# A two-layer recurrent, attention and expert kernel on one core: head 2 loaded from another queue, 47 expert tiles in place of 48, and the gating of the second recurrence spread over the expert tiles

### What is the reference?

```python
x = L0_attn_x
xn = _layernorm(x, axis=-1)
s = _L0_attn_ref(xn, L0_attn_W)            # a gated recurrence over the tokens
g = _silu(_L0_ffn_ref(xn, ...))            # convolution, 16-head attention, 8 dense experts
x = x + s * g
xn = _layernorm(x, axis=-1)
s = _L1_attn_ref(xn, ...)                  # second recurrence, below
g = _silu(_L1_ffn_ref(xn, ...))            # 16 experts, each token in its best 2
x = x + s * g
```

```python
u, z = (uv[..., :INNER], uv[..., INNER:])  # uv = h @ W_in.T, h = scaled xn
u = _silu(u)
lam = jax.nn.sigmoid(u @ W_dt.T + b_dt)
s = lam_t * s + (1.0 - lam_t) * u_t        # step by step over the tokens
s = s * _silu(z)                           # gating
y = s @ W_out.T                            # output product; the result is xn + y
```

### What was edited?

1. The 12 loads of head 2 move from ACT to SP, behind SP's loads of head 1 and ahead of its first `place_maxima`.
2. NT is 47, the most tiles that can be filled: (2·2048 + 127·16) / 128, rounded down. The groups at the end become 2 and 1 tiles instead of 2, 1 and 1. A group's normalising stands in the loop for all but the last two groups.
3. POOL no longer multiplies `of_tile` or gates the first half. DVE does both.
4. The z activations get eight buffers of their own (`z_all`, in `big`), and ACT's waits for free buffers go. `te_cmp` and `xtT` move to other parts of `big`, so ACT's second four lam activations no longer wait for `te`.
5. On DVE, `te` goes behind `recur(0)` (`name_experts`), and `hot_w` behind the output products (`weigh_experts`).
6. Gating (`gate_states`) and taking of the products (`take_states`) move into DVE's tile loop, and the output products (`states_out`) into PE's, one chunk of 512 tokens per tile. PE's wait before the tiles no longer includes them.

The diff, cut to its core:

```diff
-NT = 16 * -(-((2 * N + (P - 1) * E1) // P) // 16)
...
+NT = (2 * N + (P - 1) * E1) // P
+GROUPS = [*(range(i, i + 4) for i in range(0, NT - 3, 4)), range(NT - 3, NT - 1), range(NT - 1, NT)]
...
+        z_all = big[:, 7 * N:9 * N].rearrange("p (i q) -> p i q", q=CH)
...
             load_keys(sp, 1, 1)
+            sp.wait_ge(q0_parts_out, 16 * PARTS)
+            load_queries(sp, 2, q2_in)
+            load_keys(sp, 2, 0)
+            load_keys(sp, 2, 1)
...
-            for k in range(2):
-                pool.wait_ge(far_set, k + 1)
-                nc.gpsimd.tensor_tensor(of_tile[k][:, :, 0:NT], of_tile[k][:, :, NT:2 * NT],
...
-            pool.wait_ge(lam_scan, 1)
-            for c in range(C):
-                pool.wait_ge(second_act, SECOND_ACT.n("Z", c))
-                nc.gpsimd.tensor_tensor(lam[0][:, c * CH:(c + 1) * CH], lam[0][:, c * CH:(c + 1) * CH], z_tmp[c],
...
-            act.wait_ge(q0_parts_out, 16 * PARTS)
-            load_queries(act, 2, q2_in)
-            load_keys(act, 2, 0)
-            load_keys(act, 2, 1)
...
-                    if j:
-                        act.wait_ge(te_set, 1)
...
+            for i in range(2 * C):
+                n = SECOND_MM.n("Z", i)
+                act.wait_ge(second_mm, n)
+                nc.scalar.activation(z_all[:, i, :], PS[:, bank_of(n), :], ACT.Silu).then_inc(second_act, 1)
...
-                dve.wait_ge(number_set, k + 1)
+                dve.wait_ge(far_set, k + 1)
+                ch.step(v.tensor_tensor(of_tile[k][:, :, 0:NT], of_tile[k][:, :, NT:2 * NT],
...
             recur(0)
+            name_experts()
             place_tokens()
             recur(1)
...
+            def gate_states(c):
+                dve.wait_ge(lam_scan, 2)
+                for j in range(2):
+                    dve.wait_ge(second_act, SECOND_ACT.n("Z", j * C + c))
+                    v.tensor_tensor(lam[j][:, c * CH:(c + 1) * CH], lam[j][:, c * CH:(c + 1) * CH], z_all[:, j * C + c, :],
+                                    ALU.mult).then_inc(gated, 1)
+
+            def take_states(c):
+                dve.wait_ge(second_mm, SECOND_MM.n("Y", c))
+                v.tensor_tensor(chunk(s1, c), PS[:, S1B, :].rearrange("p (t d) -> p t d", t=TC),
                                 chunk(xn2, c), ALU.add).then_inc(second_dve, 1)
...
             for n in range(NT):
+                if 3 <= n < 3 + C:
+                    take_states(n - 3)
                 if n + 1 < NT:
                     multiply(n + 1)
                 if n > 0:
                     take_output(n - 1)
+                if n < C:
+                    gate_states(n)
+                if n == 3 + C:
+                    weigh_experts()
...
+            def states_out(c):
+                pe.wait_ge(gated, 2 * (c + 1))
+                if c > 0:
+                    pe.wait_ge(second_dve, SECOND_DVE.n("Y", c - 1))
+                for i in range(TC):
+                    at = slice((c * TC + i) * P, (c * TC + i + 1) * P)
+                    for j in range(2):
+                        mm = pe.matmul(PS[:, S1B, i * P:(i + 1) * P], lam[j][:, at],
+                                       mat("wout")[:, j * P:(j + 1) * P], start=(j == 0), stop=(j == 1))
+                mm.then_inc(second_mm, 1)
...
             pe.wait_ge(second_act, SECOND_ACT.total)
-            pe.wait_ge(second_dve, SECOND_DVE.total)
...
                 if n > 0:
                     outputs(n - 1)
+                if 2 <= n < 2 + C:
+                    states_out(n - 2)
```

More of the change, by code:

```diff
@@ L967, in _ @@
                 for i, group in enumerate(GROUPS):
-                    if n == min(max(group[-1] + 2, NT - 2 if group[-1] >= NT - 6 else 0), NT - 1):
+                    if n == min(group[-1] + 2, NT - 1):
                         roots(i)
@@ L1262, in _, with name_experts @@
                                 far[:, k, :].unsqueeze(2).broadcast_to([P, T, NT]), ALU.is_equal).then_inc(far_set, 1)
[L1263 removed]
                 v.tensor_tensor(in_tile[:, k, :, :], row("iota").unsqueeze(1).broadcast_to([P, T, P]),
                                 near[:, k, :].unsqueeze(2).broadcast_to([P, T, P]), ALU.is_equal).then_inc(in_tile_set, 1)
[L1266 removed]
+                dve.wait_ge(far_set, k + 1)
+                ch.step(v.tensor_tensor(of_tile[k][:, :, 0:NT], of_tile[k][:, :, NT:2 * NT],
+                                        row("iota")[:, k * T + 1:(k + 1) * T + 1].unsqueeze(2).broadcast_to([P, T, NT]),
+                                        ALU.mult))
                 v.tensor_scalar(of_tile[k][:, :, NT:2 * NT], of_tile[k][:, :, NT:2 * NT], col("token"), None, ALU.mult)\
                     .then_inc(of_tile_set, 1)
[L1269 to L1279 removed]
+            def name_experts():
+                ch.step(v.tensor_tensor(te_cmp, row("iota")[:, 0:NT].unsqueeze(2).broadcast_to([P, NT, E1]),
+                                        end[:, :].unsqueeze(1).broadcast_to([P, NT, E1]), ALU.is_ge))
+                ch.step(v.tensor_reduce(te[:, :], te_cmp, AX.X, ALU.add))
+                ch.step(v.tensor_scalar(te[:, :], te[:, :], float(E1 - 1), None, ALU.min))
+                v.tensor_copy(te_i[:, :], te[0:1, :]).then_inc(te_set, 1)
             def recur(j):
@@ L1302, in _, with weigh_experts @@
             recur(0)
+            name_experts()
             place_tokens()
             recur(1)
-            dve.wait_ge(lam_scan, 2)
-            for c in range(C):
-                dve.wait_ge(second_act, SECOND_ACT.n("Z", C + c))
-                v.tensor_tensor(lam[1][:, c * CH:(c + 1) * CH], lam[1][:, c * CH:(c + 1) * CH], z_tmp[c],
-                                ALU.mult).then_inc(z1_used, 1)
-            for c in range(C):
-                n = SECOND_MM.n("Y", c)
-                dve.wait_ge(second_mm, n)
-                v.tensor_tensor(chunk(s1, c), PS[:, bank_of(n), :].rearrange("p (t d) -> p t d", t=TC),
-                                chunk(xn2, c), ALU.add).then_inc(second_dve, 1)
-            dve.wait_ge(second_dve, SECOND_DVE.n("Y"))
-            dve.nop().then_inc(s_gated, C)
+            def gate_states(c):
[7 more added lines that the diff above has]
+                v.tensor_tensor(chunk(s1, c), PS[:, S1B, :].rearrange("p (t d) -> p t d", t=TC),
+                                chunk(xn2, c), ALU.add).then_inc(second_dve, 1)
+            def weigh_experts():
+                dve.wait_ge(second_dve, SECOND_DVE.n("Y"))
+                for k in range(2):
+                    v.tensor_tensor(hot_w[:, :, k * E1:(k + 1) * E1], hot[:, k, :, :], over_e(wgt[:, k, :]), ALU.mult)\
+                        .then_inc(hot_w_set, 1)
+                dve.nop().then_inc(s_gated, C)
             def multiply(n):
@@ L1358, in _ @@
                     take_output(n - 1)
+                if n < C:
+                    gate_states(n)
+                if n == 3 + C:
+                    weigh_experts()
                 for i, group in enumerate(GROUPS):
-                    if n == group[-1] + 3 and i < len(GROUPS) - 4:
+                    if n == group[-1] + 3 and i < len(GROUPS) - 2:
                         finish_outputs(i)
-            finish_outputs(len(GROUPS) - 4)
             take_output(NT - 1)
-            for i in range(len(GROUPS) - 3, len(GROUPS)):
+            for i in range(len(GROUPS) - 2, len(GROUPS)):
                 finish_outputs(i)
@@ L1739, in _ @@
                     fill("Z", i, from_h(2 + j, c))
-            for c in range(C):
-                def mms(bank):
-                    for i in range(TC):
-                        at = slice((c * TC + i) * P, (c * TC + i + 1) * P)
-                        for j in range(2):
-                            last = pe.matmul(bank[:, i * P:(i + 1) * P], lam[j][:, at],
-                                             mat("wout")[:, j * P:(j + 1) * P], start=(j == 0), stop=(j == 1))
-                    return last
-                pe.wait_ge(z0_used, c + 1)
-                pe.wait_ge(z1_used, c + 1)
-                pe.wait_ge(second_act, SECOND_ACT.n("Z", c))
-                fill("Y", c, mms)
+            def states_out(c):
[8 more added lines that the diff above has]
+                mm.then_inc(second_mm, 1)
             def expert(n):
```

41 lines of the change are left out of this document (4 added, 37 removed).

### What did one profiled run look like?

One profiled execution on the slowest core, in us unless ns is written; L12 is line 12 of the kernel. 1 busy time (PEld: TensorE's weight loads), 2 busy tenths in 40 slices (PEclk: granted clock), 3 DMA queues, 4 the chain that ended last, 5 costly groups with the idle time before them and its releaser, 6 DMA issues.

```text
span 1244.2 us, 19532 instructions
## 1 busy us (share of the span) xinstructions
PE 1135.2 (91%) x6442; PEld 478.2 (38%) x6442; DVE 915.1 (74%) x1384; ACT 807.4 (65%) x1497; POOL 357.3 (29%) x867
## 2 busy tenths in 40 slices
PE   5969999999999999999999769999999576899994
PEld 2312222222222222222222354444444252899993
DVE  3769999999999999999999244333333879356665
ACT  2668888898888988898889633333333453155551
POOL 0466653243122531223112010000000014356751
PEclk9869999999999999999999969999999869899995
DMA  3313321032100321002010240000000012377743
GB/s 110 124 39 79 93 67 52 29 97 58 44 28 28 93 61 46 28 28 66 28 44 30 74 177 17 17 10 24 17 17 1 0 35 70 100 229 236 235 137 115
DMA packets 65461, 86.47 MB, mean 69 GB/s; under 512 B 28610, under 2 KB 39882, under 8 KB 65106
## 3 DMA queue, kind: packets, MB, share of 16 engines
q1 hardware_dynamic: 54170, 70.13, 17.9%
q0 software_dynamic: 10272, 13.58, 4.7%
q10 hardware_dynamic: 926, 1.57, 0.4%
HBM read 59.38 MB, written 25.82 MB: 68 GB/s over the span
## 4 chain that ended last, share of the span: by engine, by line
PE 37%; issue 33%; POOL 19%; DVE 7%; DMA 2%; ACT 2%; POOLq 0%; SPq 0%; ACTq 0%; DVEq 0%
PE PS L1595 9%; PE PS L1603 8%; PE PS L1770 7%; POOL neg_m L632 5%; POOL big L445 4%; PE PS L1780 3%; POOL big L463 2%; DVE mx L1051 1%; PE PS L1402 1%; POOL m_cols L637 1%; POOL m_rest L640 1%; POOL m_cols L639 1%; POOL m_rest L638 1%; POOL m_cols L641 1%; PE PS L1501 1%
## 5 line engine op out<-in xcount | busy, mean ns | idle before, releaser
L1051 DVE TENSOR_REDUCE mx<-PS 128x1 f32<-128x1024 f32 x512 | 593.9, 1212 | 26.5 <-PE PS L1474 15.5
L1489 PE MATMUL PS<-big 59*128 59x512 bf16 x1024 | 296.1, 387 | 9.6 <-ACT xn L822 1.9
L1474 PE MATMUL PS<-big 56*128 56x512 bf16 x1024 | 202.9, 386 | 20.3 <-DMA big<-parts_dram 8.4
L822 ACT ACTIVATE ctx_sb<-PS 128x512 f32<-128x512 f32 x344 | 187.9, 606 | 22.5 <-PE PS L1489 22.5
L822 ACT ACTIVATE xn<-PS 128x512 f32<-128x512 f32 x340 | 185.9, 606 | 23.4 <-PE PS L1489 23.4
L822 ACT ACTIVATE xnT<-PS 128x512 f32<-128x512 f32 x340 | 185.8, 606 | 21.0 <-PE PS L1489 21.0
L1489 PEld LDWEIGHTS PS<-big 59*128 59x128 bf16 x1024 | 73.2, 94 | 327.4 <-ACT ctx_sb L822 99.0
L1128 DVE TENSOR_TENSOR ctx_sb<-xcT,PS 128x512 f32<-128x512 f32 x128 | 87.9, 687 | 142.2 <-PE PS L1603 74.4
L862 ACT ACTIVATE xcT<-PS,col_sb 128x512 f32<-128x512 f32 x128 | 87.8, 687 | 140.8 <-PE PS L1595 124.6
L632 POOL TENSOR_SCALAR neg_m<-mx 128x1 f32<-128x1 f32 x256 | 68.6, 286 | 376.9 <-DVE mx L1051 376.9
L1595 PE MATMUL PS<-xnT,w_bufs 128*128 128x512 f32 x256 | 134.6, 609 | 0.2 <-ACT xcT L862 0.2
(11 more groups left out here) (249 smaller groups left out, 1141.6 us busy)
## 6 DMA issues: line engine op xcount, KB each, us to landing
big<-in_w_in SPq DMA_DIRECT2D x48, 512.0 KB, 4.4
o_dram<-o_sum SPq DMA_DIRECT2D x64, 256.0 KB, 2.2
big<-parts_dram POOLq DMA_DIRECT2D x42, 128.0 KB, 4.6
w_bufs<-o_dram SPq DMA_DIRECT2D x4, 1024.0 KB, 5.1
w_bufs<-in_w SPq DMA_DIRECT2D x16, 256.0 KB, 2.6
big<-in_w_out SPq DMA_DIRECT2D x2, 2048.0 KB, 11.4
big<-parts_dram SPq DMA_DIRECT2D x58, 48.0 KB
big<-m_dram SPq DMA_DIRECT2D x128, 3.0 KB
```

Source lines behind the costliest of these rows:

```text
L822: nc.scalar.activation(probs[i % SLOTS][:, r, :], PS[:, SB + n % SLOTS, :], ACT.Exp, scale=DH ** -0.5).then_inc(exp_done, 1)
L1051: v.tensor_reduce(mx[:, b % 2, 2 * u + half:2 * u + half + 1], PS[:, MB + 2 * half:MB + 2 * half + 2, :].rearrange("p b n -> p (b n)"), AX ...
L1474: mm = pe.matmul(PS[:, MB + 2 * half + k, :], q_all[rows_of, h, t * P:(t + 1) * P], k_all[rows_of, h, half * CH:(half + 1) * CH], start=Tr ...
L1489: pe.matmul(PS[:, SB + n % SLOTS, :], k_all[rows_of, h, at:at + P], q_all[rows_of, h, qc * CH:(qc + 1) * CH], start=True, stop=True).then_ ...
```

### What were the times without the change?

| what | value |
|---|---|
| median of three runs | 1244.83 us |
| profiled execution, its own time | 1246.12 us |
| its span | 1244.2 us |
| granted TensorE clock, mean | 0.946 |
| PE busy | 1135.2 us (91%) |
| DVE busy | 915.1 us (74%) |
| ACT busy | 807.4 us (65%) |
| POOL busy | 357.3 us (29%) |

### Did it help?

Run time went down by 0.88%.

The kernel after took 1234.73 us (median of seven runs, 1232.04 to 1238.07), the kernel before beside it 1245.7 us (seven runs). The ratio is 0.9912, 95% interval 0.9898 to 0.9926: 11.0 us less (9.2 to 12.7), where 14.3 us less and 1230.5 us were predicted. The predicted range, 1225.5 to 1237.5 us, holds the time; the forecast itself lies outside the interval. The profiled execution took 1235.5 us, its span is 1233.6.

The account below looks back on a forecast made before the run. Two full stages (DVE in attention, PE in the expert tiles) were taken as the bound, gaps ahead costing full length. Terms -5.1 - 13.5 - 2.8 + 7.1 + 1.3 - 1.3 = -14.3 us gave 1230.5 us; range 1225.5 to 1237.5.

Parts of the forecast that it names:

- Head 2 on SP: Start of attention: PE's wait for head 2's loads goes, POOL is late next, second turn of maxima 5.1 us earlier.
- keeps that: Attention: DVE's full stage behind the second turn of maxima carries the whole 5.1 us on.
- Rival 3: Start of attention: loads land late or POOL's next splitting takes the gain back; 1235.6 us, chance 0.11.
- Up to the first hidden product: Ahead of the tiles: earlier recurrences and placing, output products gone from the chain; first hidden product 13.5 us earlier.
- Rival 1: Ahead of the tiles: two long gathers shrink to the third's 1.05 us, 4.2 us less, 1226.3 us; chance 0.09.
- the weights are in time: Ahead of the tiles: `te` is ready at 1047.1 and a weight load lands 4.4 us after its issue.
- 1.3 us for landing: Ahead of the tiles: a gather lands 1.3 us after POOL has issued it, a length taken from a scatter.
- In the tiles: Expert tiles: one tile less, -2.8 us; output products in, +7.1; cold clock, +1.3; no stall.
- rival 2: Expert tiles: output products wait for DVE, up to 14.4 us, 1244.9 us, or 1237.7 at half; chance 0.07.
- the cold start: Start of the tiles: one cold start costing 2.8 us, 1.3 us more inside the tiles; bounds 0 and 2.8 more.
- rival 4: Expert tiles: PE's clock stays at 0.50; 1258.5 us with ten cold tiles and all four lots; chance 0.03.
- The end: Last scatters on POOL: seven are left in place of eight, 1.3 us less.

Follow-up runs that it names:

- E1: Kernel before with only head 2's twelve loads moved from ACT to SP: 1241.28 us, 0.9965 of before.
- E2: Kernel after with head 2's twelve loads back on ACT: 1239.86 us, 0.9952 of before.
- E13: Kernel after, unchanged, run once more for its own spread: 1233.3 us, 0.9897 of before.
- E5: Kernel after with DVE held ahead of `recur(1)` until POOL has gone on behind its third gather: 1234.95 us, 0.9916 of before.
- E10: Kernel after with DVE held ahead of `recur(1)` until the second gather's rows have landed: 1233.93 us, 0.9909 of before.
- E11: Kernel after with E10's hold, and weights of tiles 2 and 3 loaded only when the third gather's rows have landed: 1231.18 us, 0.9876 of before.
- E12: Kernel after with the edits of E7, E8, E10 and E11 together: 1226.93 us, 0.9853 of before.
- E14: Kernel after with E10's hold and the edits of E7 and E8, only tile 0's weights ahead of the gathers: 1227.33 us, 0.985 of before.
- E6: Kernel after with gating (on DVE) and output products ahead of the tiles again, each lot in its own bank: 1232.9 us, 0.9909 of before.
- E7: Kernel after with POOL splitting block 1's maxima ahead of loading head 3's queries: 1231.07 us, 0.9891 of before.
- E8: Kernel after with last groups of 2, 2, 2 and 1 tiles in place of 4, 2 and 1: 1231.34 us, 0.9887 of before.

### Why was the prediction right, and where it was off?

**Head 2 on SP.** Right: -4.9 us by the means, 5.1 predicted, and 3.9 and 5.1 by E1 and E2; POOL is late next, as predicted. That DVE's full stage "keeps that" holds but for the rows of maxima, which take 0.9 to 2.8 us in an execution. Rival 3 (the gain is lost) seemed half true in the trace after and fell with E1, E2 and E13.

**Up to the first hidden product.** Right: -13.0 by the means for 13.5. `recur(1)` starts 3.7 us earlier (3.9 predicted): the multiplications took the 0.94 us of the nearest row, DVE still waited 1.41 us for the lam products behind them, and the small steps went from 1.22 to 0.21 us. These 3.7 us are read from the rows; no run undoes the placing alone. Rival 1 fell: the gathers kept their lengths, and E5 and E10 show that DVE's steps make them long. Its price, 4.2 us, was wrong too: with free gathers the rows land no earlier, as 2 MB of weights stand ahead of them. The prediction checked only that the weights are in time, not what they hold up. Its 1.3 us for landing fit (1.5 for the third) by luck, because the third was issued as the weights were done.

The rule of the Trainium skill, "SBUF — State Buffer", "Who interferes with whom", that a two-input tensor_tensor leaves descriptor generation free (marked there as inferred), was held to these steps in rival 1. They are a scalar_tensor_tensor and a scan, and the trace decides for them: 2.3 to 4.1 us beside them, 1.0 to 1.1 without, in four kernels (E10, E11, E12, E14).

**In the tiles.** Right: +6.0 for 5.6, with lots of 1.79 us, 2.79 us for a tile (1187.01 - 1184.22), no wait of PE (rival 2), and the cold start within the bound (2.8 us lost; rival 4). A slip in rival 4's price, 1.7 us for a cold lot where 16 records at 0.097 are 1.55, changes nothing: six cold tiles and three lots are 16.2 us in place of 16.7. But E6 shows the sum to be that of any order: what the spreading takes from ahead of the tiles it puts into them. What is won at this place, 8.3 us from the 64th turn to the last hidden product even with the products ahead, is by the rows one tile less (2.8), the earlier placing (3.7), and the smaller cold loss in E6 (2.5 us in place of before's 2.8 + 1.5).

**The end.** This step failed: "Seven are left: 1.3 us less". The last scatter is issued 14.25 us behind the last hidden product in place of 15.69, but it lands later, so that -0.5 us is left by the means (-0.1 in the two profiles). The step left the landing as it was in before, 2.32 us to the reading back. Over eight executions with a row of seven it was 2.3 to 4.3 us (mean 3.25), in six with a row of eight or five 2.30 to 2.34.

The DMA packets in the traces show what stands there: one packet of 16 KB on the queue that the profile calls instruction (q8). The packets of after from 1208.27 to 1210.42 us, by queue (number, MB, share of 16 engines; q0 has POOL's scatters):

```profile
q0 software_dynamic: 32, 0.07, 9.3%
q8 instruction: 1, 0.02, 3.2%
```

In after this packet lasts from 1.54 to 2.64 us behind the last scatter's issue; the scatter's last data packet starts at 2.63, and its packets end at 2.98, where in the eight executions with a short landing they end at 1.87 to 1.88. In six executions the 16 KB packet starts 0.55 to 1.86 us behind the issue, the scatter's last packet ends 0.0 to 0.7 us behind its end, and the landing takes 2.8 to 4.3 us. In the other eight it starts 5.5 us ahead of the issue (the three with a row of eight), at the issue (E2), or 1.83 us or more behind it, as the scatter's packets are ending or done (E7, E8, E12, E14), and the landing takes 2.30 to 2.36 us. As E2 and E7 have rows of seven, it is the moment of this packet and not the length of the row that goes with the long landing. No run moves the packet alone.

**The sum.** By the means the stretches give -12.9 us; against the forecast they are off by +0.2, +0.5, +0.4, +0.8 and -0.5 us, in the order of the table. That is just outside the interval of the first comparison (11.0 us less, 9.2 to 12.7) and inside that of E13 (12.8 us less than before, 9.3 to 16.3). The first turn of the maxima itself stands anywhere from 61.5 to 65.2 us into the span, with nothing changed ahead of it but the queue of head 2's loads (61.5 and 63.0 with them on ACT, 61.7 to 65.2 on SP). The 1.9 us between 12.9 and 11.0 are not settled.

### What carries over to other kernels?

Two profiled executions differ by 2 us where nothing was changed; a term of that size is settled by doing and undoing the one part, and by a second profile of the same kernel, not by one pair of traces. Work that is moved from ahead of a full stage into it is not won: price what the engine does in sum, from its first instruction on, with the cold start. Where an early value releases large transfers, ask what small transfer on the critical path now stands behind them; a wait that looks like its issue may be the queue.

### What did the runs show that was not expected?

- A hold on "POOL has gone on behind its gather" let DVE go 0.7 us after the first gather's start, while the second and third were still to be worked on (E5). E10, whose hold waits for a landing, had no such trouble.
- An indirect gather of one tile takes from 2.8 to 6.9 us from its issue to PE's turn, by the weights ahead of it and DVE's steps beside it (E14, after).
- The landing of the last scatter is 2.3 us, or 2.8 to 4.3 where a 16 KB packet of the instruction queue stands beside it, as told above.
